# The graph attention of a four-layer network moved into the loop of the recurrence that follows it

## What was changed

The two phases become one. Chunks 0 and 1 go through the graph attention in its prologue; each later pair goes through it during the recurrence of the pair before, in two parts for each chunk: `graph_a` (transpose, products with W, scores) in half-step 1 or 3, `graph_b` (softmax, transpose, aggregation, output) in half-step 2 or 4. The last pair's recurrence has none. The graph part uses PSUM banks 2 and 3 of `ring`, which hold u3's product of the same half-step, and the products of W pass through them two at a time. All later weights but u3 and u5 are loaded during the attention phase, and all of them are transposed and split in the one prologue. The sigmoids of z and r are written as (1 + tanh(x/2)) / 2, the factor of r being in u5 and that of z in the update of h. `y_neg`, `tok` and `z` live in the staging memory of the weights.

```diff
+                later.load(sp)
...
+class LaterWeights:
...
+    def load(self, sp):
...
+def graph_and_recurrence_phase(nc, x, ident, psum, a, weights, out):
...
+        y_neg = w_stage[:, 0, :, :].rearrange("p o (c d) -> p (o c) d", d=D)
+        tok = w_stage[:, 1, :, :].rearrange("p o (c d) -> p (o c) d", d=D)
+        z = w_stage[:, 2, :, :]
+        wa_terms = hv
...
+                even, odd = group * 2 + 2, group * 2 + 3
+                self.graph_a = {1: even, 3: odd}.get(self.k) if goes_on else None
+                self.graph_b = {2: even, 4: odd}.get(self.k) if goes_on else None
+                self.graph_stats = {0: even, 1: odd}.get(self.k) if goes_on else None
+                self.graph_norm = {0: even, 2: odd}.get(self.k) if goes_on else None
+                self.stats = {3: even, 5: odd}.get(self.k) if goes_on else None
+                self.norm = {4: even, 5: odd}.get(self.k) if goes_on else None
+                self.after_a = {2: even, 4: odd}.get(self.k) if goes_on else None
+                self.after_b = {3: even, 5: odd}.get(self.k) if goes_on else None
...
-                            act.activation(z[:, m, :], z[:, m, :], ACT.Sigmoid, bias=bias[:, 0, m:m + 1])\
+                            act.activation(z[:, m, :], z[:, m, :], ACT.Tanh, bias=bias_half[:, 0, m:m + 1], scale=0.5)\
...
-                        act.activation(rhp.hi[:], rh[:], ACT.Copy).then_inc(rh_hi_ready, 1)
+                        act.activation(rhp.hi[:], r[:], ACT.Copy).then_inc(rh_hi_ready, 1)
+                    if s.graph_b is not None:
+                        exponential(s.graph_b)
                     if not s.last:
                         act.wait_ge(hu_ready, (n + 1) * FT)
                         act.activation(hu[:, 1, :], ring[:, 3, :], ACT.Copy).then_inc(hu_copied, 1)
+                    if s.graph_a is not None:
+                        graph_high(s.graph_a)
...
+                        copy_hw(s.graph_a, 0)
+                        copy_hw(s.graph_a, 1)
...
-                            act.activation(r[:, m, :], r[:, m, :], ACT.Sigmoid, bias=bias[:, 1, m:m + 1])\
+                            act.activation(r[:, m, :], r[:, m, :], ACT.Tanh, bias=bias_half[:, 1, m:m + 1], scale=0.5)\
                                 .then_inc(r_done, 1)
-
-                normalise(0, 0)
+                    if s.graph_a is not None:
+                        copy_hw(s.graph_a, 2)
+                        copy_hw(s.graph_a, 3)
+                    if s.graph_b is not None:
+                        graph_out(s.graph_b)
+                    if s.norm is not None and s.k == 5:
+                        normalise(rn, hn[1], s.norm, 1, (agg_ready, (n - 3) * FT))
+                    if s.graph_norm is not None:
+                        graph_normalise(s.graph_norm, 0 if s.k == 0 else 1)
...
+                graph_normalise(0, 0)
...
+                graph_high(1)
+                exponential(0)
+                graph_out(0)
+                for t in range(CT):
+                    copy_hw(1, t)
+                exponential(1)
+                normalise(rn, hn[0], 0, 0)
+                graph_out(1)
                 enter(0, 0)
-                normalise(1, 1)
+                act.wait_ge(b_ready, 5)
+                normalise(rn, hn[1], 1, 1)
...
+                def update(s, m):
+                    n = s.n
+                    old, new = s.h_before(), h[s.other]
+                    dve.wait_ge(hv_done, (n - 1) * FT + m + 1)
+                    dve.tensor_tensor(hv[:, m, :], hv[:, m, :], old[:, m, :], ALU.subtract).then_inc(hv_minus_h, 1)
+                    dve.wait_ge(hv_minus_h, (n - 1) * FT + m + 1)
+                    dve.scalar_tensor_tensor(hv[:, m, :], z[:, m, :], 1.0, hv[:, m, :], ALU.add, ALU.mult)\
+                        .then_inc(hv_gated, 1)
+                    dve.wait_ge(hv_gated, (n - 1) * FT + m + 1)
+                    dve.scalar_tensor_tensor(new[:, m, :], hv[:, m, :], 0.5, old[:, m, :], ALU.mult, ALU.add)\
+                        .then_inc(h_done, 1)
...
-                        dve.tensor_tensor(rh[:], r[:], old[:], ALU.mult).then_inc(rh_done, 1)
+                        dve.scalar_tensor_tensor(r[:], r[:], 1.0, s.h_before()[:], ALU.add, ALU.mult).then_inc(rh_done, 1)
                         dve.wait_ge(rh_hi_ready, n)
-                        dve.tensor_tensor(rhp.lo[:], rh[:], f32(rhp.hi[:]), ALU.subtract).then_inc(rh_lo_ready, 1)
+                        dve.tensor_tensor(rhp.lo[:], r[:], f32(rhp.hi[:]), ALU.subtract).then_inc(rh_lo_ready, 1)
+                    if s.graph_b is not None:
+                        graph_attention(s.graph_b)
+                    if s.graph_a is not None:
+                        graph_low(s.graph_a)
...
+                    if s.stats is not None:
+                        recurrence_stats(s.stats)
+                    if s.graph_stats is not None:
+                        x_stats(gn, s.graph_stats)
...
+                        update(s, 0)
+                    if s.graph_b is not None:
+                        copy_attT(s.graph_b)
+                    if not s.first:
+                        update(s, 1)
...
+                    if s.graph_a is not None:
+                        graph_scores(s.graph_a)
+                    if s.graph_b is not None:
+                        graph_out(s.graph_b)
...
+                x_stats(gn, 0)
+                dve.wait_ge(weights.ext_loaded, 16 * 6)
...
+                x_stats(gn, 1)
+                dve.wait_ge(weights.w_loaded, 16 * 3)
+                dve.tensor_tensor(w_stage[:, :, :, 0:D], w_stage[:, :, :, 0:D], w_stage[:, :, :, D:2 * D], ALU.add)\
+                    .then_inc(halves_added, 1)
...
+                graph_low(0)
...
+                graph_scores(0)
+                graph_low(1)
+                graph_attention(0)
+                copy_attT(0)
+                graph_out(0)
+                graph_scores(1)
+                recurrence_stats(0)
+                graph_attention(1)
+                copy_attT(1)
+                graph_out(1)
+                recurrence_stats(1)
...
+                def graph_rows(c):
+                    pe.wait_ge(gn.hn_ready, c + 1)
+                    transposes(g_hn, 0, g_xT_ready)
+
+                def graph_product(c, t):
+                    stat = [pair(g_hT, slice(None), k, slice(t * P, (t + 1) * P)) for k in range(FT)]
+                    product(pe, ring[:, 2 + t % 2, 0:WX], stat, moving(g_w)).then_inc(hw_ready, 1)
+
+                def graph_s2(c):
+                    pe.wait_ge(hw_copied, c * CT + 3)
+                    product(pe, ring[:, 2, :], moving(wa2), moving(g_hT)).then_inc(s2_ready, 1)
+
+                def graph_attT(c):
+                    pe.wait_ge(att_ready, c + 1)
+                    for t in range(CT):
+                        last = pe.transpose(ring[:, 2, t * P:(t + 1) * P],
+                                            att[:, t, :, :].rearrange("p g j -> p (g j)"), ident[:])
+                    last.then_inc(attT_ready, 1)
+
+                def graph_aggregate(c):
+                    pe.wait_ge(attT_copied, c + 1)
+                    for g in range(2):
+                        for t in (2 * g, 2 * g + 1):
+                            last = pe.matmul(ring[:, 2 + g, (t % 2) * D:(t % 2 + 1) * D], attT[:, t, :],
+                                             hw[:, t, 0:D], start=True, stop=True)
+                        last.then_inc(y_ready, 1)
...
+                        if s.after_a is not None:
+                            pe.wait_ge(e_sum, s.after_a + 1)
+                        if s.after_b is not None:
+                            pe.wait_ge(x_plus_pos, (s.after_b + 1) * 2)
...
+                        if s.graph_a is not None:
+                            if s.step == 0:
+                                pe.wait_ge(r_added, n * FT)
+                            graph_rows(s.graph_a)
...
+                    if s.enters is not None or s.graph_a is not None or s.graph_b is not None:
+                        pe.wait_ge(hu_copied, (n + 1) * FT)
                     if s.enters is not None:
-                        pe.wait_ge(hu_copied, (n + 1) * FT)
                         enter(s.enters, s.other)
+                    if s.graph_a is not None:
+                        pe.wait_ge(g_hT_lo_ready, (s.graph_a + 1) * FT)
+                        graph_product(s.graph_a, 0)
+                        graph_product(s.graph_a, 1)
+                    if s.graph_b is not None:
+                        graph_attT(s.graph_b)
                     if not s.last:
                         pe.wait_ge(agg_lo_ready, (n + 1) * FT)
-                        if s.step == 0 and not s.first:
+                        if s.step == 0 and not s.first and s.graph_a is None:
...
+                    if s.graph_a is not None:
+                        for t in (2, 3):
+                            pe.wait_ge(hw_copied, s.graph_a * CT + t - 1)
```

(210 more changed lines are left out.)

526 lines of the change are left out of this document (153 added, 373 removed).

## The program it belongs to

```python
h = jnp.maximum(_layernorm(x, axis=-1), 0.0)
x = x + _L2_gnn_ref(h, W, a, beta, adj)
h = jnp.maximum(_layernorm(x, axis=-1), 0.0)
x = x + _L3_gnn_ref(h, adj, adj, ...)

def _L2_gnn_ref(x, W, a, beta, mask):
    h = jnp.einsum('bnc,cf->bnf', x, W)
    s1 = jnp.einsum('bnf,f->bn', h, a[:F_, 0])
    s2 = jnp.einsum('bnf,f->bn', h, a[F_:, 0])
    e = jax.nn.leaky_relu(s1[:, :, None] + s2[:, None, :], negative_slope=0.2)
    att = jax.nn.softmax(e * mask[None, :, :], axis=2)
    return jax.nn.elu(jnp.einsum('bij,bjf->bif', att, h) + beta * h)

def _L3_gnn_ref(x, in_mat, out_mat, ...):
    h = x
    for _ in range(3):
        a_in = jnp.einsum('nm,bmd->bnd', in_mat, h)
        a_out = jnp.einsum('nm,bmd->bnd', out_mat, h)
        av = jnp.concatenate([a_in, a_out], axis=-1)
        z = jax.nn.sigmoid(_lin(av, w3_w, w3_b) + _lin(h, u3_w, u3_b))
        r = jax.nn.sigmoid(_lin(av, w4_w, w4_b) + _lin(h, u3_w, u3_b))
        hv = jnp.tanh(_lin(av, w5_w, w5_b) + _lin(r * h, u5_w, u5_b))
        h = (1.0 - z) * h + z * hv
    return h
```

## The kernel as it stood

| | before |
|---|---|
| median of three runs | 1679.87 us |
| profiled execution: time, span | 1679.06 us, 1677.2 us |
| TensorE (PE) busy | 1538.0 us, 92% |
| VectorE (DVE) busy | 1244.1 us, 74% |
| ScalarE (ACT) busy | 1001.9 us, 60% |
| GpSimd (POOL) busy | 515.4 us, 31% |
| attentions | to 622 us |
| graph phase | 622 to 825 us |
| recurrence phase | 825 to 1677 us |

### Its profile

One profiled execution on the slowest core, in us unless ns is written; L12 is line 12 of the kernel. 1 busy time (PEld: TensorE's weight loads), 2 busy tenths in 40 slices (PEclk: granted clock), 3 DMA queues, 4 the chain that ended last, 5 costly groups with the idle time before them and its releaser, 6 DMA issues.

```text
span 1677.2 us, 40854 instructions
## 1 busy us (share of the span) xinstructions
PE 1538.0 (92%) x16248; PEld 1316.6 (78%) x16248; DVE 1244.1 (74%) x2509; ACT 1001.9 (60%) x1794; POOL 515.4 (31%) x626
## 2 busy tenths in 40 slices
PE   3999999999999936787599999999999999999997
PEld 3889998988988826666488888888888888888885
DVE  3778788788999957887657676767767676776766
ACT  3666667676777735666456555555565656556453
POOL 2667776767788862221100010000000000000000
PEclk9999999999999967998799999999999999999999
DMA  8000000022233341000100000000000000000000
GB/s 239 28 3 0 0 0 2 3 53 53 50 66 59 58 84 50 1 0 0 1 1 1 26 1 13 13 0 25 0 13 13 0 25 0 13 13 0 26 0 25
DMA packets 36914, 40.07 MB, mean 24 GB/s; under 512 B 12000, under 2 KB 31968, under 8 KB 36832
## 3 DMA queue, kind: packets, MB, share of 16 engines
q0 software_dynamic: 4608, 16.78, 5.3%
q1 hardware_dynamic: 32224, 22.13, 4.6%
HBM read 13.74 MB, written 8.39 MB: 13 GB/s over the span
## 4 chain that ended last, share of the span: by engine, by line
PE 40%; ACT 6%; DVE 3%; issue 1%; ACTq 0%; DVEq 0%
PE scores L85 24%; PE ring L85 11%; DVE l_rhp_lo L1347 2%; ACT l_rhp_hi L1265 2%; ACT l_z L1258 2%; PE scores L1453 2%; ACT l_tok L1252 1%; ACT l_hu L1262 1%; PE ring L1429 1%; PE ring L1485 1%; PE ring L1403 1%; PE ring L1413 0%; ACT l_hn_a L1237 0%; DVE x L1337 0%; DVE l_w_stage L1316 0%
## 5 line engine op out<-in xcount | busy, mean ns | idle before, releaser
L1212 POOL TENSOR_TENSOR l_var_eps<-l_mean_var,l_eps 128x4 f32<-128x4 f32 x16 | 8.2, 510 | 651.5 <-DVE l_mean_var L1312 651.5
L1347 DVE TENSOR_TENSOR l_rhp_lo<-l_rh,l_rhp_hi 128x1024 fp32r<-128x1024 f32 x48 | 58.8, 1226 | 184.3 <-ACT l_rhp_hi L1265 184.3
L293 POOL TENSOR_TENSOR at_s<-at_s,at_mx 128x512 f32<-128x512 f32 x128 | 137.9, 1100 | 57.1 <-DVE at_mx L487 57.1
L85 PE MATMUL scores<-l_agg_hi,l_w_hi 128*128 128x512 f32 x384 | 152.9, 398 | 0.0
L85 PE MATMUL scores<-l_agg_lo,l_w_hi 128*128 128x512 f32 x384 | 151.6, 395 | 0.0
L85 PE MATMUL scores<-l_agg_hi,l_w_lo 128*128 128x512 f32 x384 | 151.5, 395 | 0.0
L299 POOL TENSOR_TENSOR at_s<-at_s,at_rtotal 128x512 f32<-128x512 f32 x128 | 129.6, 1044 | 35.0 <-DVE at_rtotal L493 34.7
L374 ACT ACTIVATE at_s<-at_s 128x512 f32<-128x512 f32 x128 | 78.3, 643 | 71.9 <-POOL at_s L293 71.9
L482 DVE SCALAR_TENSOR_TENSOR at_s<-scores,at_mask 128x512 f32<-128x512 f32 x128 | 87.2, 681 | 42.1 <-PE scores L591 42.0
L1275 ACT ACTIVATE l_hv<-scores,l_bias 128x512 f32<-128x512 f32 x96 | 66.1, 689 | 85.6 <-PE scores L85 85.6
L387 ACT ACTIVATE at_pT<-ring 128x512 f32<-128x512 f32 x128 | 66.5, 603 | 51.6 <-PE ring L626 51.6
(11 more groups left out here) (232 smaller groups left out, 5021.1 us busy)
## 6 DMA issues: line engine op xcount, KB each, us to landing
x<-at_beta_less_one POOLq DMA_DIRECT2D x16, 512.0 KB, 4.6
x<-at_o POOLq DMA_DIRECT2D x16, 512.0 KB, 6.5
out_x<-x SPq DMA_DIRECT2D x16, 512.0 KB, 2.9
x<-in_x SPq DMA_DIRECT2D x1, 6656.0 KB, 29.3
l_w_stage<-in_L_gnn_w_w SPq DMA_DIRECT2D x3, 512.0 KB, 5.2
x<-in_x SPq DMA_DIRECT2D x1, 1024.0 KB, 10.5
at_stage<-in_L_gnn_w_qkv SPq DMA_DIRECT2D x3, 256.0 KB, 3.1
x<-in_x SPq DMA_DIRECT2D x1, 512.0 KB, 4.0
```

Of the source, the lines that this page charges most:

```text
L85: last = pe.matmul(out, s, m, start=(begins and n == 0), stop=(ends and n == len(terms) - 1))
L293: pool.tensor_tensor(sr, sr, mx[:, r, :].unsqueeze(2).to_broadcast([P, CT * 2, N]), ALU.subtract).then_inc(s_shifted, 1)
L1347: dve.tensor_tensor(rhp.lo[:], rh[:], f32(rhp.hi[:]), ALU.subtract).then_inc(rh_lo_ready, 1)
```

## Timing with the edit

Faster: a run takes 4.0% less time than it did.

| | before | after |
|---|---|---|
| median | 1680.62 us (4 runs, 1679.85 to 1681.96) | 1614.01 us (4 runs, 1612.69 to 1615.52) |
| span of the profiled execution | 1677.2 us | 1610.9 us |
| graph phase's first statistics | 624.07 us | 621.84 us |
| recurrence's first product (u3) | 839.21 us | 674.91 us |
| from there to the end | 838.0 us | 936.0 us |

The period of a half-step runs from TensorE's first product of r*h to that of the next half-step. The ratio is 0.9603, with a 95% interval of 0.9587 to 0.9619: faster by 4.0%.

The account below looks back on a forecast made before the run. TensorE bounds the recurrence, a circle through the engines the graph phase. Recurrence start 680 + existing rest 838 + woven chunks 111 + waits 8 = 1637 us span; with 2.7 us to measured time, 1640 us, range 1622 to 1664.

Parts of the forecast that it names:

- The recurrence is bound by TensorE, and VectorE has room: Recurrence: TensorE busy 558.5 of 560 us at full clock; VectorE, 71% busy, stays below 80% with 8 to 9 us more per chunk.
- 14 chunks at 7.9 us, plus 8 us of waits, 119 us in all: Woven recurrence: 14 chunks' graph work adds 111 us to full TensorE; waits for the low part of r*h get 8 us.
- The recurrence itself keeps its 838 us: From the recurrence's first product to the end: the existing work took 838 us and keeps it, before woven work is added.
- Prologue of 56 us: Two chunks before the recurrence: 13.5 + 18 + 20.7 + 4 = 56 us, so it begins near 680 instead of 839 us.
- Tanh in place of sigmoid is neutral: Recurrence's z and r: writing their sigmoids as tanh was taken as neutral, with no time added or saved.
- The early loads and the single preparation of weights: Prologue, within the 13.5 us to the first product: the wait for the weights goes, but their 20 transposes come in.
- The rival, waits of 1.6 us in each of 28 half-steps: Woven half-steps: fixed engine order makes TensorE wait 1.6 us each, gain gone, 1683 us; chance of slower 0.05.

## Review

### Why the prediction missed on the low side

The main cause of the result was forecast: the graph attention of 14 of the 16 chunks went from a phase of its own, in which TensorE was idle for nearly a third of the time, into a loop that keeps it busy. From the first statistics of the graph attention to the first product of the recurrence 215.1 us passed before (839.21 - 624.07) and 53.1 us after (674.91 - 621.84); the recurrence grew by 98.0 us, from 838.0 to 936.0. That is 64.0 us less, nearly all of the 66.3 us by which the span fell. The forecast was 1640 us, the time is 1614.01 us.

Filled idle time is only half of the gain. For the same 16248 matmuls TensorE's idle time fell by 33.5 us (from 139.2 to 105.7) and its busy time by 32.8 us (from 1538.0 to 1505.2). Before, from the first statistics to the recurrence, it was busy 149.2 us:

```profile
622.00:839.00 217.00, 149.18 (x828) 129.15 (x828) 165.38 (x421) 118.74 (x241) 42.97 (x94) 0.84 0.06 13
```

and after:

```profile
622.00:675.00 53.00, 26.72 (x129) 21.91 (x129) 32.90 (x86) 22.24 (x43) 10.31 (x19) 0.73 0.12 11
```

The 14 chunks so took 149.2 - 26.7 = 122.5 us of its busy time there, and 101.9 us in the loop, where the granted clock was 0.99 instead of 0.84 (0.90 from 700 to 804 us, in the loop of the old phase) and one burst of matmuls begins before the one ahead of it has ended. How much of the 20.6 us is clock and how much is overlap was not separated. Step by step:

- **The recurrence is bound by TensorE, and VectorE has room: right.** TensorE is busy 99.5 of 100 us with the graph work woven into its loop (700 to 800 us), VectorE 79%.
- **14 chunks at 7.9 us, plus 8 us of waits, 119 us in all: the term that was mis-sized.** With the graph attention of chunks 2 to 15 left out of the loop, the changed kernel's span fell from 1610.9 to 1506.3 us. The 14 chunks so cost 104.6 us with their waits, 7.5 us each, and not 8.5. Both parts were too large. TensorE's busy time for them is 7.3 us each and not 7.9. I had taken 7.9 us from the busy time of a TensorE that often ran dry, 8.5 us at a granted clock of 0.91, and these two numbers give 7.7 us, so 3 us of the miss are a slip in the sum. The rest fits this: busy time counts each burst to the end of its last matmul, and in a full engine the next burst begins before that. The eight matmuls of the aggregation, alone before and in front of a product after, show it:

```profile
799.99 1.96 PE L1019 MATMUL scores<-l_hw,l_attT 128*128 128x256 f32 x8
804.49 0.39 PE L85 MATMUL scores<-l_w_hi,l_hT_hi 128*128 128x258 f32 x1 [2.54 <-DVE l_hT_lo L937]
```

```profile
1075.72 1.89 PE L1365 MATMUL ring<-gr_hw,gr_attT 128*128 128x256 f32 x8
1077.26 0.58 PE L80 MATMUL scores<-gr_agg_hi,gr_w_hi 128*128 128x512 f32 x1
```

  They are busy 1.96 us and 1.89 us, but in the full engine the next matmul starts 1.54 us after their first. The waits, which I had put at 8 us, came to 3.1 us: from 675 us to the end TensorE is idle 18.7 us in the changed kernel and 15.6 us without the woven work.
- **The recurrence itself keeps its 838 us: wrong, and not foreseen.** It takes 831.1 us when nothing is woven in, and a half-step without graph work takes 16.78 us instead of 16.98. It is the placement of the operands in SBUF, which the new list of tensors shifted. With 32 unused bytes a partition put ahead of them, the changed kernel took 1622.91 us instead of 1614.01 and such half-steps 16.98 us; with the same 32 bytes the kernel before took 1673.46 us instead of 1680.15. This is 7 to 9 us of the result, and an accident of the change.
- **Prologue of 56 us, as 13.5 to the first product, 18 to the second chunk's, 20.7 for that chunk and 4 for the entry: nearly right,** 53.1 us. They measured 14.2 (636.02 - 621.84), 16.2 (652.18 - 636.02), 19.6 (to the end of the second chunk's last addition to x, 670.53 + 1.23) and 3.2 us.
- **Tanh in place of sigmoid is neutral: right for the old kernel, wrong for the new one.** In the kernel before, sigmoid written as tanh changed nothing by itself (ratio 0.9999, 0.9988 to 1.001): its graph phase uses exp and its recurrence sigmoid and tanh, and its trace holds one table load in the recurrence. In the woven loop it is a condition of the gain: with sigmoid put back the changed kernel took 1669.39 us, with 57 more loads of 1283 ns. Each half-step with a softmax holds four of them, and TensorE waited up to 2.5 us at a time for r*h. The Trainium skill, "ScalarE: Activation LUTs", section "Table sets: the hidden batching unit", has exp and tanh in one set and sigmoid in another that also holds tanh. The traces agree: 58 loads where the loop mixes exp, sigmoid and tanh, one where it has exp and tanh.
- **The early loads and the single preparation of weights:** loading the weights early in the old kernel changed nothing that can be measured (ratio 1.0, 0.9979 to 1.0022). The single preparation was not tried by itself; it is part of the 53.1 us.
- **The rival, waits of 1.6 us in each of 28 half-steps:** it did not come about here; the longest idle time of TensorE between matmuls in the woven loop was 0.6 us. It did with sigmoid put back, where the waits came from the table loads. On top of the 1640 us its 45 us would have given 1685 us and not 1683.

The errors add up: 119 - 104.6 = 14.4 us too much for the chunks, 838.0 - 831.1 = 6.9 us for the bare recurrence, 2.9 us of the prologue, and 2.2 us by which the attentions ended earlier in the profiled run, which no run here tells from the spread between runs. That is, but for rounding, the 26 us of the miss.

### What to carry to other kernels

Price work that is to move into a full engine by start-to-start distances, not by the busy time it shows where the engine starves; here the busy time was too high, 122.5 us for work that added 104.6 us to the full loop, waits included. Before two loops are woven into one, list the ScalarE functions of both: two phases that each get by with one table may need four loads per pass together, and rewriting one function can decide most of the gain. When a list of tensors changes, compare the distance between matmuls of a stretch that was not changed: it tells a shift of placement from the effect under study.
